# A macaron layer: maxima of the scores computed further ahead, inside the FFNs, and projections cut into small pieces

### What is the reference?

```python
x = x + 0.5 * ffn(layernorm(x))
x = x + attention(layernorm(x))      # causal, softmax(q k^T / 4) v, then @ Wo.T + bo
x = x + 0.5 * ffn(layernorm(x))
# ffn(x) = (gelu_tanh(x @ Wg.T) * (x @ Wu.T)) @ Wd.T
```

### What was edited?

Of the first half's 192 maxima, 96 are placed in the first FFN (67 before), all of four groups; 148 maxima of the second half are placed in the middle FFN (127 before), and 16 more of them (AHEAD) in the end of the first attention. A seventh slot for keys is added in the place of a scratch tile, so the masked maxima write their elementwise result back to PSUM. The last block's projections are spread over steps 4 to 14 of the first attention. The output projection of blocks 0 and 2, the norm after it and its transposes are cut into pieces that go one by one through the shared PSUM bank X0. At most four maxima (STEP_MAX) go into an attention step. Waits are named by bank.

```diff
-            KSLOTS = 6
+            KSLOTS = 7
-            EARLY_SLOTS = {(2, 0): 4, (2, 1): 4, (2, 2): 2, (2, 3): 2, (2, 4): 2, (2, 13): 6, (2, 14): 6, (2, 15): 6,
-                           (3, 0): 4, (3, 1): 4, (3, 2): 3, (3, 3): 2, (3, 4): 2,
-                           (3, 11): 4, (3, 12): 4, (3, 13): 4, (3, 14): 4, (3, 15): 4}
+            EARLY_SLOTS = {(2, 0): 6, (2, 1): 6, (2, 2): 4, (2, 3): 2, (2, 4): 2, (2, 13): 6, (2, 14): 6, (2, 15): 6,
+                           (3, 0): 5, (3, 1): 5, (3, 2): 4, (3, 3): 4, (3, 4): 4, (3, 9): 3, (3, 10): 3,
+                           (3, 11): 6, (3, 12): 6, (3, 13): 6, (3, 14): 6, (3, 15): 6}
-            EARLY = 3
+            EARLY = 4
+            AHEAD = 16
+            STEP_MAX = 4
+            MID0 = N_HALF + AHEAD
-            MID_SLOTS = {(0, 4): 5, (0, 5): 4, (0, 6): 5, (0, 7): 4, (0, 8): 5}
-            MID_SLOTS |= {(0, q): 5 for q in range(11, NQ)} | {(1, q): 4 if q == 2 else 5 for q in range(NQ)}
-            MID_TURNS = {(1, 3): NG_H}
+            MID_SLOTS = {(0, q): 5 for q in range(4, 9)} | {(0, q): 6 for q in range(11, NQ)} | {(1, q): 6 for q in range(NQ)}
+            MID_SLOTS |= {(0, 15): 5, (1, 2): 5, (1, 10): 5}
+            MID_TURNS = {(0, 15): NG_H, (1, 10): NG_H + 1}
...
-            BRIDGE = {(4, 0): 2, (5, 0): 1, (5, 1): 1, (5, 3): 1, (6, 0): 1, (6, 1): 1, (6, 3): 1}
+            N_BRIDGE = 12
             def quota(d):
-                if d < 8:
-                    return (0, 0, 0, 0, 2, 5, 8, 12)[d]
-                return 12 + (d - 7) * (N_HALF - N_EARLY - 12) // 29
+                if d < 15:
+                    return max(0, 2 * (d - 6))
+                if d < 38:
+                    return 16 + (d - 14) * (N_HALF - N_EARLY - 16) // 23
+                return N_HALF - N_EARLY + (d - 37) * AHEAD // 9
             def late_quota(d):
-                whole, first = NHQ * len(chunks) - LATE, 2 * 32 - (N_MID - 112)
-                return (d - 49) * first // 16 if d < 66 else first + (d - 65) * (whole - first) // 72
+                return (d - SPLIT + 1) * (NHQ * len(chunks) - LATE) // 92
...
-            LAST_UNITS = {(4, 1): 0, (5, 0): 1, (6, 0): 2, (6, 2): 3}
-            LAST_ROWS = {(4, 3): (0, 1), (5, 2): (2, 3)}
+            TURN_Q, SPLIT_Q, LOW_Q = (4, 1), (4, 2), (5, 0)
+            LAST_UNITS = {(6, 1): 0, (8, 1): 1, (10, 1): 2, (11, 2): 3}
+            LAST_ROWS = {(7, 1): (0, 1), (9, 1): (2, 3)}
+            THIRD_PARTS = {(8, 2): 0, (10, 2): 1, (12, 2): 2, (14, 1): 3}
-            WEIGHT_STEP = 38
-            HEADS_STEP, SUM_STEP, TURN_STEP = {39: 0, 148: 2}, {42: 0, 151: 2}, {46: 0, 156: 2}
+            WEIGHT_AT = (27, 1)
+            NEXT = 113
+            HEADS_AT = {(35, 0): (0, 0), (36, 0): (0, 1)}
+            SUMS_AT = {(37, 1): (0, 0), (38, 1): (0, 1)}
+            STATS_AT = {(39, 1): (0, (0, 1)), (39, 2): (0, (2, 3))}
+            ROOTS_AT = {(40, j): (0, j) for j in range(ROOT_PARTS)}
+            NORMED_AT = {(41, 0): (0, 0), (41, 1): (0, 1), (41, 3): (0, 2), (42, 0): (0, 3)}
+            TURNS_AT = {(43, 0): (0, 0), (44, 0): (0, 1)}
...
-            TAILS = (max(a for a in max_at if a < SPLIT) + 1, max(max_at) + 1)
+            TAILS = (SPLIT, max(max_at) + 1)
...
-                junk = tb("junk", [P, 2, BT], BF16)
+                k_extra = tb("k_extra", [P, NHQ, BT], BF16)
...
+                        def project_half(b, j):
+                            pe.wait_ge(s["x_free"], sum_use[b, j])
+                            for i in range(2):
+                                n = 0
+                                for pl in range(PL):
+                                    for a, c in PASSES:
+                                        last = nc.tensor.matmul(psum[:, X0, i * H:(i + 1) * H],
+                                                                ot_even[:, a, pl, (2 * j + i) * P:(2 * j + i + 1) * P],
+                                                                wt_o[:, c, pl, :], start=(n == 0), stop=(n == 5))
+                                        n += 1
+                            last.then_inc(s["x_full"], 1)
...
-                            if c == qt and n >= 2:
-                                dve.wait_ge(s["max_read"], n - 1)
-                                nc.vector.tensor_tensor_reduce(out=junk[:, hd % 2, 0:cols], in0=psum[:, bank, 0:cols],
+                                nc.vector.tensor_tensor_reduce(out=psum[:, bank, 0:cols], in0=psum[:, bank, 0:cols],
```

More of the change, by code:

```diff
@@ L85, in as_f32, with norm_stats @@
             return ap.bitcast(F32)
-        def norm_stats(b):
-            for i in range(SUB):
+        def norm_stats(b, tiles=range(SUB)):
+            for i in tiles:
                 t = b * SUB + i
@@ L96, in build_program, with inverse_root @@
         ROOT_OPS = 11
+        ROOT_PARTS = 4
         MAGIC = float(0x5F3759DF)
-        def inverse_root(dve, s, use, b):
+        def inverse_root(dve, s, use, b, parts=range(ROOT_PARTS)):
             tiles = slice(b * SUB, (b + 1) * SUB)
@@ L103, in inverse_root @@
             n = ROOT_OPS * use
[L104 to L108, removed]
+            for part in parts:
+                if part == 0:
+                    nc.vector.tensor_scalar(t.bitcast(I32), v.bitcast(I32), 1, None, ALU.logical_shift_right).then_inc(s["newton"], 1)
+                    nc.vector.tensor_scalar(half, v, -0.5, None, ALU.mult).then_inc(s["newton"], 1)
+                    dve.wait_ge(s["newton"], n + 2)
+                    nc.vector.tensor_scalar(y.bitcast(I32), t.bitcast(I32), -1.0, MAGIC, ALU.mult, ALU.add).then_inc(s["newton"], 1)
+                    continue
+                step = part - 1
                 dve.wait_ge(s["newton"], n + 3 * step + 3)
@@ L150, in unit_bank @@
             def unit_bank(n):
-                return (0 if n >= NU * (NB - 1) else 4) + (n % NU == 3)
+                return 0 if n >= NU * (NB - 1) else 4 + (n % NU == 3 and n < 2 * NU)
             def row_bank(n):
-                return 1 if n >= SUB * (NB - 1) else 5
+                return 0 if n >= SUB * (NB - 1) else 5
             groups = [(0, 0), (0, 1), (1, 0), (1, 1), (0, 2), (0, 3), (1, 2), (1, 3)]
@@ L224, in slot_work @@
                     for q in range(NQ):
[L225 to L230, removed]
+                        n = slots.get((b, q), 0)
+                        mine = [(first + k, len(work) + k) for k in range(n)]
+                        counts = places.get((b, q), (min(n, 2), min(max(n - 2, 0), 2), max(n - 4, 0)))
+                        cuts = (0, counts[0], counts[0] + counts[1], n)
+                        work += [("max", e) for e, _ in mine]
+                        first += n
+                        at[b, q] = [[u for _, u in mine[a:z]] for a, z in zip(cuts, cuts[1:])]
                         if (b, q) in turns:
@@ L268, in max_steps @@
                     r = key_load(g, c)
-                    ready = [keys_free(r) + 2] if r >= 4 else []
-                    ready += [queries_free(g) + 2] if g >= QSLOTS else []
-                    at.append(max([d, at[-1]] + ready))
+                    ready = [free + 2 for free in (keys_free(r), queries_free(g)) if free and not free <= SPLIT <= d]
+                    d = max([d, at[-1]] + ready)
+                    at.append(d + 1 if at[-STEP_MAX:] == [d] * STEP_MAX else d)
                 return at
@@ L276, in program @@
             max_end = [max_at[NHQ * ends[g] + NHQ - 1] for g in range(NG_A)]
-            turn_at = [{-2: 1, -1: SPLIT + 1}.get(max_end[g], max_end[g] + 2) for g in range(NG_A)]
+            turn_at = [{-2: g - 1, -1: SPLIT + 1}.get(max_end[g], max_end[g] + 2) for g in range(NG_A)]
             for g in EARLY_TURNS.values():
@@ L317, in x_numbers @@
                     for d in range(first, end):
[L318 to L323, removed]
+                        for j in range(4):
+                            for g in turned(d) if j == 0 else ():
+                                turns[g] = n
+                                n += 1
+                            if (d, j) == WEIGHT_AT:
+                                weights.append(n)
+                                n += 1
+                            for table, to in ((HEADS_AT, planes), (SUMS_AT, halves), (TURNS_AT, turned_planes)):
+                                if (d, j) in table:
+                                    to[table[d, j]] = n
+                                    n += 1
+                            if j == 2 and gathered(d) is not None:
+                                gathers[gathered(d)] = n
+                                n += 1
@@ L361, in max_bank, with max_before @@
                 if n < N_EARLY:
-                    return 4 + early_place["max", n] % 2
+                    return slot_bank(early, early_place["max", n])
                 if n < N_EARLY + N_BRIDGE:
-                    return (2, X0)[(n - N_EARLY) % 2]
-                if N_HALF <= n < LATE:
-                    return 4 + mid_place["max", n] % 2
```

(145 more changed lines are left out.)

244 lines of the change are left out of this document (110 added, 134 removed).

### What did one profiled run look like?

The page is one execution under the profiler, slowest core; times in us unless marked ns, Lnnn a source line. Parts: engine busy times, 40 slices in busy tenths (PEclk is TensorE's granted clock), DMA queues, the critical chain, the costliest instruction groups (busy, mean ns, idle before and its releaser), DMA issues.

```text
span 1065.3 us, 23388 instructions
## 1 busy us (share of the span) xinstructions
PE 1017.7 (96%) x9514; PEld 702.5 (66%) x9514; DVE 696.6 (65%) x1605; ACT 553.5 (52%) x1008; POOL 97.2 (9%) x337
## 2 busy tenths in 40 slices
PE   5999999999999788989999999999999999999998
PEld 4888888887887444348877774344444434588887
DVE  7986545557547668845778875879889861443333
ACT  6754442442443667763322226877887877633232
POOL 0000000000001326320000000111011111100000
PEclk9999999999999989999999999999999999999999
DMA  7010043043031453121000000111120100000000
GB/s 205 2 28 8 7 133 71 7 133 71 1 87 52 105 142 85 48 68 35 1 1 21 1 1 22 36 43 37 43 72 3 42 3 2 2 1 1 20 1 20
DMA packets 85181, 44.18 MB, mean 41 GB/s; under 512 B 47954, under 2 KB 85074, under 8 KB 85074
## 3 DMA queue, kind: packets, MB, share of 16 engines
q1 hardware_dynamic: 85074, 42.69, 15.3%
HBM read 25.63 MB, written 16.78 MB: 40 GB/s over the span
## 4 chain that ended last, share of the span: by engine, by line
PE 83%; DVE 7%; ACT 3%; issue 2%; DMA 2%; POOL 1%; SPq 0%; ACTq 0%; POOLq 0%; DVEq 0%
PE psum L1016 17%; PE psum L763 15%; PE psum L857 10%; PE psum L946 9%; PE psum L1035 8%; PE psum L778 8%; PE psum L885 6%; PE psum L881 3%; DVE attn_part_max L1553 2%; PE psum L810 2%; ACT attn_prob L1344 2%; PE psum L991 1%; PE psum L822 1%; PE psum L123 1%; PE psum L958 1%
## 5 line engine op out<-in xcount | busy, mean ns | idle before, releaser
L1339 ACT ACTIVATE attn_prob<-psum 128x512 f32<-128x512 f32 (+3 forms) x508 | 237.0, 545 | 79.9 <-PE psum L857 78.1
L1553 DVE TENSOR_REDUCE attn_part_max<-psum 128x1 f32<-128x512 f32 x384 | 241.5, 684 | 36.7 <-PE psum L885 18.6
L763 PE MATMUL psum<-ffn_xt,all_w_hi 128*128 128x512 f32 x512 | 167.8, 409 | 0.0
L946 PE MATMUL psum<-attn_prob,attn_vals 128*32 128x512 f32 (+3 forms) x1280 | 148.8, 539 | 6.7 <-POOL attn_prob L677 6.2
L1556 DVE CUSTOM_DVE_ANT_0 attn_junk<-psum,attn_mask 128x128 bf16<-128x128 f32 (+3 forms) x256 | 116.0, 488 | 48.1 <-PE psum L885 31.1
L1380 ACT ACTIVATE ffn_act_out<-psum 128x512 f32<-128x512 f32 x64 | 38.3, 598 | 144.8 <-PE psum L1016 144.1
L1035 PE MATMUL psum<-all_w_hi,ffn_inner 128*128 128x256 f32 x512 | 103.8, 287 | 0.2
L763 PEld LDWEIGHTS psum<-ffn_xt,all_w_hi 128*128 128x128 f32 x512 | 91.8, 190 | 17.2
L778 PE MATMUL psum<-all_w_hi,ffn_inner 128*128 128x256 f32 x512 | 101.5, 282 | 0.3 <-DVE all_x L1504 0.2
L763 PE MATMUL psum<-ffn_xt,all_w_lo 128*128 128x512 f32 x256 | 101.6, 397 | 0.0
L677 POOL TENSOR_SCALAR_AFFINE_SELECT attn_prob<-attn_prob 128x128 f32<-128x128 f32 x256 | 71.8, 298 | 241.2 <-ACT attn_prob L1339 180.3
(11 more groups left out here) (162 smaller groups left out, 1657.3 us busy)
## 6 DMA issues: line engine op xcount, KB each, us to landing
qk_rows<-qkv_parts SPq DMA_DIRECT2D x16, 384.0 KB, 2.6
qk_rows<-qkv_parts SPq DMA_DIRECT2D x16, 256.0 KB, 3.0
attn_k_early<-qk_rows SPq DMA_DIRECT2D x9, 384.0 KB, 3.6
attn_q_early<-qk_rows SPq DMA_DIRECT2D x8, 384.0 KB, 3.9
attn_vals<-v_rows SPq DMA_DIRECT2D x48, 64.0 KB, 3.8
attn_q_more<-qk_rows SPq DMA_DIRECT2D x8, 384.0 KB, 3.6
attn_k_more<-qk_rows SPq DMA_DIRECT2D x8, 384.0 KB, 4.6
attn_k_late<-qk_rows SPq DMA_DIRECT2D x7, 384.0 KB, 3.5
```

The source lines that it names most:

```text
L763: last = nc.tensor.matmul(psum[:, 2 * m + q % 2, :], w_part[a][:, 3 * g + m, pl, o:o + P], xt[:, b % 2, c, pl, :], start=(n == 0), stop=(n ...
L946: last = nc.tensor.matmul(psum[32 * hd:32 * hd + 32, O0, at:BT], vals[:, key_slot(r) * SUB + kb % SUB, VALUES_AT[hd]:VALUES_AT[hd] + 32], ...
L1339: nc.scalar.activation(prob[:, n % PRING, at:BT], psum[:, score_bank(n), at:BT], ACT.Exp).then_inc(s["exp"], 1)
L1553: nc.vector.tensor_reduce(to, psum[:, bank, :], AX.X, ALU.max).then_inc(s["max_read"], 1)
```

### How long did it take before?

| what | us |
|---|---|
| median of 3 runs | 1063.77 (1062.69 to 1064.51) |
| the profiled execution, its own time | 1067.03 |
| its span in the trace | 1065.3 |
| TensorE busy | 1017.7 (96%) |
| VectorE busy | 696.6 (65%) |
| ScalarE busy | 553.5 (52%) |
| GpSimd busy | 97.2 (9%) |

### Did it help?

Run time went up by 2.1%.

The changed kernel took 1086.28 us (median of 4 runs, 1083.67 to 1087.8) against 1064.14 beside it: 1.021 times as long, 95% interval 1.0185 to 1.023. It is slower by 22 us, and outside the forecast range.

A forecast was written before the change was run, and what follows sets the result against it. The prediction took TensorE to be full in nearly every stage, except the first attention. Costs of +5.4, +3.9 and +1.5 us and savings of 3.3, 7 and 8 gave -7.5, from 1063.8 to 1056 us, range 1046 to 1065.

The forecast's parts named there:

- the sum: Whole kernel: +5.4 + 3.9 + 1.5 - 3.3 - 7 - 8 = -7.5 us, from 1063.8 to about 1056 us.
- the relief of the second attention: Second attention: 37 maxima fewer (321 to 284), evenly spread, save at most 9.4 us; taken as -8 us.
- 0.186 us: FFN steps: cost of one maximum, from 4.25 us for a plain step and 5.18 us with five maxima.
- the sum had 10.8 with its allowance for VectorE: FFNs: +5.4 us for 29 more maxima in the first, +3.9 for 21 in the middle, +1.5 for VectorE.
- VectorE would be the tighter engine with six in a step: FFN steps with six maxima: VectorE needs 5.47 us against 5.37 of TensorE.
- 0.254 as four matmuls one after another: Attention steps: one maximum costs 0.254 us, as four matmuls at 40/626 us each.
- The floor named for ScalarE: Second attention: four exponentials of 608 ns make 2.43 us for a full step, close under the present step.
- -3.3 and -7 us forecast: First attention: -3.3 us for 13 fewer maxima (125 to 112), -7 us for half of its idle time.
- Idle time was credited: First attention: spreading the last block's projections and cutting the output projection gives back half of TensorE's idle time, -7 us.
- The slower way that was named: FFN bank pairs cost TensorE 0.25 us in each of 28 steps, first attention stays idle: 1069 us; slower had chance 0.16.

### Why was the prediction wrong?

The forecast was 1056 us, 8 faster; the kernel took 1086.3, 22 slower. No term of the sum held. (A maximum is here a tile of scores that VectorE reduces to row maxima ahead of the softmax; the attention steps are numbered 0 to 47 in the first attention and 48 to 159 in the second.)

**The main cause: the second half's maxima were taken so far ahead that their keys were not there, and the FFN charged in full for it.** The step that failed is the relief of the second attention: -8 us for 37 maxima fewer, "evenly spread". With so many done ahead they could not be spread evenly, as the keys to work on ran out. With the middle FFN's 21 extra maxima alone put back, the kernel took 1071.5 us: 14.8 of the 22 us. In that run the middle was 6.8 us shorter, and the second attention, doing 21 maxima more, was 7.3 us shorter too. The changed kernel enters the second attention with 164 maxima done (148 and 16 ahead). It had no more keys to work on until a key slot, the buffer for a chunk of keys, came free, placed no maxima in steps 63 to 65, and then TensorE stood three times for 1.5 to 1.7 us before the first maximum of a chunk whose keys had been sent for 4 us earlier and took 3.4 us to land. These waits are 4.8 us; behind the first of them the granted clock was also 0.50 for some 3 us. Letting maxima follow a freed slot by four steps instead of two, with every count kept, took the waits away and gave 7.0 us back (1079.3). Leaving out the 16 ahead alone gave 7.7 (1078.6), 6.2 of it in the second attention. All three runs close or shrink the same hole, so their gains don't add up.

**A maximum in an FFN was mis-sized.** The prediction had 0.186 us, from the number of matmul records in a stretch. The step itself, from gelu to gelu, says 5.31 us with five and 5.54 with six, and 4.20 us with none: 0.22 to 0.23 each. Neither stretch was cut at whole steps: the one without maxima (125 us) held 3.2 us in which TensorE was idle, which made its step 4.25, and the one with five counted 112 records in 20 us, where steps of 29 matmuls and 5.31 us make 109, so its step came out at 5.18. The first FFN became 10.3 us longer with 29 more and the middle 7.6 with 21: 17.9 us where the sum had 10.8 with its allowance for VectorE. Put back, the 29 returned 8.7 to 9.4 us of it and the 21 returned 6.8: 0.30 to 0.32 each, waits with them. That VectorE would be the tighter engine with six in a step was wrong: TensorE was busy for 20.0 of 20 us there and VectorE for 17.7.

**The second attention: -8 us forecast, -2.0 measured.** Where maxima were simply fewer the term was right in kind: steps 82 to 137 lost 39 maxima and 7.4 us, 0.19 us each, where the prediction had priced one at 0.254 as four matmuls one after another. It was given back around them: 3.2 us in steps 48 to 81, by the keys, and 2.2 in the last steps, where maxima now stand until step 139. Even the -2.0 may hold some luck: the clock in steps 48 to 81 was 0.96 in the profile before and 0.98 in the one after, up to 1.6 us. The floor named for ScalarE, four exponentials of 608 ns making 2.43 us, was also wrong: back to back they overlap and take 2.06.

**The first attention: -3.3 and -7 us forecast, +3.3 measured.** Idle time was credited as if spreading work filled it. The idle time stayed: 140.8 - 122.1 = 18.7 us before, 144.1 - 122.6 = 21.5 after. The start gained 7.2 us with 23 maxima fewer. Steps 15 to 36 lost 4.4 with 10 fewer, with waits of 2.7 us for a load of queries and 1.6 with no releaser named. The end lost 6.1 us; leaving the 16 maxima moved there out, which also brought the wide exponentials back, returned 2.8 us to the whole stage. In that last part the clock was 0.91 against 1.00, up to 3.4 us; how the rest divides is not shown. Nor did the 29 maxima moved to the first FFN help: moved back, with the middle undone as well, the first FFN gave 8.7 us and the first attention took 9.6, and the kernel took 1071.2 us against 1071.5. But 4.6 of the 9.6 were waits for rows of maxima that came late by the schedule tried there, so this shows no gain from the move, and not what the 29 cost in the first attention.

**The slower way that was named** had TensorE waiting on pairs of banks in the FFNs and the first attention keeping its idle time, 1069 us. The idle time did stay. The waits came only in part: TensorE waited nine times for VectorE ahead of maxima in the FFNs, 5.0 us in all, where it was 1.1 before, and not in each of 28 steps. What it left out is the supply of keys.

With the middle undone the kernel was still 0.6% (interval 0.4 to 0.8%) slower than before. By stage that is +10.0 us in the first FFN, +2.6 in the first attention, +0.8 in the middle and -9.3 in the second attention (up to 3.4 of the last by the clock, 0.96 in steps 48 to 81 before and 1.00 in this run). How much of it the small pieces and their single PSUM bank cost stays open: with all counts as before and the pieces kept the kernel took 1077.1 us, but 9.7 us of its first attention were waits for rows of maxima that came late by the schedule tried there.

The Trainium skill's page "TensorE: Matmul & The Clock Gate", Part 3, says that small matmuls placed on different tiles of the array run at the same time. The trace agrees: in attention a maximum is four matmuls of 32 columns, the timeline has the four of a full one in 0.39 to 0.40 us together, while the record of each is 0.38 long, and taking 39 away gave 0.19 us each, about what one matmul of 128 columns costs in the FFN (0.22).

### What carries over to other kernels?

Moving work between two stages that the same engine fills gained nothing here; price it by the period of a whole step in both, not by counting records in a stretch that cuts steps, and expect a swap at best. Before work is moved further ahead, follow the buffers that it reads: the last slot that can be filled says how far ahead it can go, and whatever lies behind it comes back as waits in the stage that was to be relieved. A count that is right in the sum can still be wrong in one place: compare the stage in parts, and read each part's granted clock before putting a difference down to the work in it.

### What did the runs show of the hardware?

Four exponentials of 128x512 in a row take less than four times one. The timeline of ScalarE, kernel after, in a step without maxima; in steps 62 to 65 one takes 600 ns (the median of 16), and four take 2.06 us together:

```profile
704.77 2.06 ACT L1417 ACTIVATE attn_prob<-psum 128x512 f32<-128x512 f32 x4 [0.39 <-PE psum L910]
```

That is (4 x 600 - 2060) / 3 = 113 ns of overlap between two of them. The Trainium skill's page "ScalarE: Activation LUTs", section "What ACT_TABLE_LOAD costs", says that ACTIVATEs back to back overlap by about 93 ns; the trace agrees in kind, with 113.

The masked maxima now write their elementwise result to PSUM in float32, not to SBUF in bf16. Reading the accumulator behind each took longer. Before, then after:

```profile
L1556 DVE DVE_READ_ACCUMULATOR2_ANT attn_part_max<- 128x1 f32 x256 | 21.2, 83 | 0.0
```

```profile
L1632 DVE DVE_READ_ACCUMULATOR2_ANT attn_part_max<- 128x1 f32 x256 | 36.1, 141 | 0.0
```

The masked operation itself went from 488 to 511 ns in the mean. How much time this cost the kernel is not shown: ahead of maxima in the FFNs TensorE waited 3.0 us for these masked operations, where it was 0.4 before, but six maxima in a step instead of five may have done that alone.
